# A graph network on one core: in five edge passes, how many edges are expanded by one-hot products and how many are gathered row by row

### Which function is being tuned?

```
h   = leaky(x @ W1 + b1) @ W2 + b2                  # per node
e   = leaky(edge_attr @ We1 + be1) @ We2 + be2      # per edge, 32 -> 64 -> 64
msg = h[src] * e * dot_scale
agg = segment_sum(msg, dst)
x   = layernorm(x + agg * res_w) * ln_g + ln_b
```

### What does the change do?

Two numbers that lay out a hybrid pass, and a third: `cell_strips` goes from 25 to 35, `cell_turn` from 8 to 4 (`cell_rest` stays at 3).

```diff
-        self.cell_strips, self.cell_rest, self.cell_turn = 25, 3, 8
+        self.cell_strips, self.cell_rest, self.cell_turn = self.strips, 3, 4
         self.cell_turns = (self.cell_strips - self.cell_rest) // 2
         self.cell_far = self.groups - self.cell_strips * (W // G)
         self.cell_rest_far = self.cell_far - self.cell_turns * self.cell_turn
```

### What did one profiled run look like?

The page is one execution under the profiler, slowest core; times in us unless marked ns, Lnnn a source line. Parts: engine busy times, 40 slices in busy tenths (PEclk is TensorE's granted clock), DMA queues, the critical chain, the costliest instruction groups (busy, mean ns, idle before and its releaser), DMA issues. The chain is left out here.

```text
span 21435.5 us, 385420 instructions
## 1 busy us (share of the span) xinstructions
PE 13504.4 (63%) x124067; PEld 11403.1 (53%) x124067; DVE 9802.8 (46%) x18585; ACT 5857.0 (27%) x11169; POOL 9834.1 (46%) x10022
## 2 busy tenths in 40 slices
PE   0344444557556656666777677767777776777465
PEld 0222223556446655565666566656656665666465
DVE  8444545446861211212555555555555455554313
ACT  0000000112553333333333333333333333333233
POOL 0455554662754344343444444444444444444342
PEclk9555565555678877777888788888988897888677
DMA  2211111111654344343333233323323332333343
GB/s 80 43 40 39 39 40 39 52 52 49 212 190 117 107 117 115 109 116 102 82 82 85 60 83 83 81 64 85 87 62 83 81 87 61 82 85 79 86 115 89
DMA packets 1281223, 1800.52 MB, mean 84 GB/s; under 512 B 558054, under 2 KB 817510, under 8 KB 1279974
## 3 DMA queue, kind: packets, MB, share of 16 engines
q1 hardware_dynamic: 978113, 1423.30, 22.5%
q0 software_dynamic: 296960, 327.11, 7.8%
q10 hardware_dynamic: 5040, 35.13, 0.4%
HBM read 1475.83 MB, written 308.76 MB: 83 GB/s over the span
## 5 line engine op out<-in xcount | busy, mean ns | idle before, releaser
L1163 POOL DMA_INDIRECT rows_buf<-feature_table,idx_buf x4320 | 4408.7, 1021 | 4727.7 <-DMA idx_buf<-src_idx 3116.0
L886 POOL DMA_INDIRECT rows_buf<-feature_parts,idx_buf x2176 | 2058.5, 946 | 2854.2 <-PE banks L941 1890.4
L928 PE MATMUL banks<-sums_space,tmp 128*128 128x192 bf16 x13720 | 2110.7, 279 | 1581.0 <-issue 1074.8
L898 ACT ACTIVATE sums_space<-banks 128x384 bf16<-128x384 f32 x3920 | 1642.3, 454 | 3278.1 <-PE banks L915 2357.4
L1243 PE MATMUL banks<-table_parts,tmp 128*128 128x64 bf16 x36750 | 1652.4, 202 | 1383.4 <-issue 1248.0
L928 PEld LDWEIGHTS banks<-sums_space,tmp 128*128 128x128 fp8e4 x13720 | 1473.3, 138 | 1827.6 <-issue 1805.9
L915 PE MATMUL banks<-table_parts,tmp 128*128 128x192 bf16 x13720 | 2087.1, 276 | 297.8 <-DMA tmp<-one_hots 280.0
L1243 PEld LDWEIGHTS banks<-table_parts,tmp 128*128 128x128 fp8e4 x36750 | 1421.6, 104 | 1588.7 <-issue 1582.5
L735 POOL DMA_INDIRECT rows_buf<-attention_table,idx_buf x1664 | 1575.0, 947 | 1438.0 <-DVE parts L1465 884.0
L1219 PE MATMUL banks<-attr_buf,params 128*128 128x256 f32 x5660 | 1907.9, 458 | 355.0 <-issue 180.5
L1314 DVE TENSOR_TENSOR onehot<-banks,early 128x448 f32<-128x448 f32 x875 | 545.5, 623 | 3349.2 <-remote 1308.5
(11 more groups left out here) (395 smaller groups left out, 21625.1 us busy)
## 6 DMA issues: line engine op xcount, KB each, us to landing
tmp<-one_hots SPq DMA_DIRECT2D x1855, 448.0 KB
attr_buf<-cell_attr SPq DMA_DIRECT2D x875, 128.0 KB
one_hots<-tmp SPq DMA_DIRECT2D x245, 448.0 KB
attr_buf<-attr SPq DMA_DIRECT2D x653, 128.0 KB
rows_buf<-feature_table,idx_buf POOLq DMA_INDIRECT x4320
gathered_rows<-rows_buf SPq DMA_DIRECT2D x208, 272.0 KB
rows_buf<-gathered_rows SPq DMA_DIRECT2D x208, 272.0 KB
rows_buf<-feature_parts,idx_buf POOLq DMA_INDIRECT x2176
```

The costliest lines, as they stand in the source:

```text
L886: pool.indirect_dma_start(out=far_rows[:, u, t, :], out_offset=None, in_=table3, in_offset=bass.IndirectOffsetOnAxis(ap=idx_buf[:, u, t:t ...
L898: act.activation(cell_rows[:, q, 0:width], bank[q][:, 0:width], ACT.Copy).then_inc(s_cells_sb, 1)
L928: ins = pe.matmul(bank[4 + h][:, half * 3 * D:(half + 1) * 3 * D], dst_cells[:, k, :, j, half], cell_rows[:, q, j % 2 * 3 * D:(j % 2 + 1) ...
L1163: pool.indirect_dma_start(out=edge_rows[:, u, t, :], out_offset=None, in_=table, in_offset=bass.IndirectOffsetOnAxis(ap=idx_buf[:, u, t:t ...
```

### How long did it take before?

| | us |
|---|---|
| median of 3 runs | 21405.54 |
| lowest and highest run | 21394.11, 21519.8 |
| profiled execution, first to last instruction (span) | 21435.5 |
| the profiled execution's own time | not given apart from its span |
| five hybrid passes with the four stretches between them | from 10236 to 19931 |

### Faster or slower?

Change in run time: -0.59%.

The changed kernel takes 21288.99 us (median of four runs, 21251.69 to 21325.08), the kernel before 21399.83 us beside it (four runs, 21373.76 to 21519.8). The ratio is 0.9941, with a 95% interval of 0.992 to 0.9962: 111 us less, half a per cent. That is a real gain (81 to 171 us by the interval) and a little less than half of the 239 us forecast. The profiled run took 21325.08 us, with a span of 21323.4 us, 112 us under the span of before, so the two traces can be subtracted from each other.

A forecast was written before the change was run, and what follows sets the result against it. It took PE as the bound, slowed beside gathers: per pass 70 near units (+310 us), 40 fewer far units (-370), 5 branches (+12), 47.8 us less; five passes -239 us from 21405.5 give 21,167 us, range 20,930 to 21,640.

The forecast's parts named there:

- slow stretch: Hybrid passes: PE starts fewer instructions while POOL gathers, costing 6.5 us per gathered group beyond a far unit's own 2.66.
- Work without gathers: Per hybrid pass: 70 more near units (+310 us), 40 fewer far units' own work at 2.66 us, 5 more branches (+12 us).
- Gathers: Per hybrid pass: 40 gathers fewer, each giving back its slow stretch; -263.7 us.
- Two mixes: Loop and part behind it: far units at 9.20 and 9.32 us, near units at 4.43, so two prices describe both.
- the sum: Five hybrid passes, each 47.8 us shorter, -239 us in all: 21,167 us; chance 0.50.
- I take the value of the hybrid loop itself: Changed loop: each remaining far unit keeps the old loop's 9.20 us, as the same gather of the same rows.
- the branch: End of each loop turn: PE's sequencer held 3.6 us, 2.44 us of it idle; 5 more a pass, +12 us.
- A near unit for less: Hybrid passes: near unit 4.27 us, far unit 9.49 us, 68.5 us less a pass, 21,063 us; chance 0.15.
- A near unit at 4.95: Hybrid passes: near unit 4.95 us, far unit 8.29 in the loop and 8.77 behind, 21,505 us; chance 0.20.
- Each remaining gather's stretch grows: Where far units are sparse: 10.53 us per far unit, 21,616 us; point of decision 9.91 us; chance 0.11.
- The issue time belongs to PE's instructions: PE in hybrid passes: fewer gathers save no issue time, work and branches are added, 22,485 us; chance 0.04.
- the marks set for the trace: Changed profile: turn 101 us, part behind 130, PE clock 0.9 or above, POOL near 0.33, issue time down over a quarter.

The follow-up runs named there:

- e2: The kernel before (25 near strips) without the indirect DMAs of the hybrid passes, far units running on zero rows: 17897.54 us.
- e1: The changed kernel (35 near strips) without the indirect DMAs of the hybrid passes, far units running on zero rows: 18989.27 us.
- e4: The changed kernel with loop turns of 16 strips and 32 far units, 2 turns a pass in place of 16: 20970.63 us, ratio 0.9785 to the kernel before.
- e13: The kernel before with its loop written out, one turn of 22 strips and 88 far units a pass, on another chip: 21932.97 us, ratio 0.9931.
- e14: The changed kernel with its loop written out, one turn of 32 strips and 64 far units a pass, on another chip: 21360.54 us, ratio 0.9674.
- e5: The changed kernel with each indirect DMA of the hybrid passes replaced by a plain one from POOL, 128 consecutive rows of 256 bytes: 18956.66 us.

### Why was the prediction right or wrong?

The mechanism was right: a near unit at PE's own 4.43 us takes the place of a far unit with a slow stretch beside it, and a gather that is not made gives its stretch back. Faster by 0.5% lies within 1%, a case that had 0.42 of the chance against 0.45 for faster. The size was off by 128 us, over half the forecast gain. Prices of a gather, each a difference between a kernel with gathers and the same kernel without:

| place | before | after |
|---|---|---|
| loop, us per gather | (138.08 - 89.42) / 8 = 6.08 | (104.72 - 77.58) / 4 = 6.79 |
| behind the loop | (279.4 - 141.2) / 16 = 8.6 | no gather (98.5 with, 98.1 without) |
| whole pass | (1828.8 - 1129.4) / 108 = 6.48 | (1804.0 - 1340.9) / 68 = 6.81 |

1129.4 and 1340.9 us are the passes of e2 and e1. Per pass, then:

- **Work without gathers**: +211.5 us (1340.9 - 1129.4), where near units, far units' own work and branches were forecast at 310.1 - 40 x 2.66 + 12.2 = +215.9. This term was right in sum, in part by luck: the branches cost some 21 us more (16 x 4.9 - 11 x 4.1 us, where 12.2 were forecast), and the waits for ACT that e2 has and e1 hardly has make up for it (11 x 2.0 us).
- **Gathers**: -236.3 us (463.1 after, 699.4 before) where -47.8 - 215.9 = -263.7 was forecast. Here is the miss: 27.4 us, less the 4.4 us of the line above, are the 23 us by which the pass fell short.

**The step that failed** is "Two mixes, 0.57 and 0.95 far units to a near one, agree within 0.12 us, so the two prices describe both." The price was put on a far unit, but it belongs to a gather in flight, and POOL runs four groups ahead. Behind the loop of before there were 16 gathers beside 20 far units, so 9.32 us per far unit was the average of 16 that cost 8.6 us more each and 4 that cost nothing. (That part also starts with some 5 us of its work done, which lowers the 9.32.) The agreement was chance: the prices are 6.08 and 8.6, not one. The step hid two errors of opposite sign in the changed kernel. A turn is 3.46 us longer than forecast, +52 us over 15 turns; the part behind the loop is 31.8 us shorter, because no gather is left in it; the opening turn gives the rest of the 23 us. The wrong carrier alone moves time from one stretch to another and leaves the sum as it is: with every gather at 6.48 us a pass gains 40 x 6.48 - 211.5 = 47.7 us. What the sum missed stands in "I take the value of the hybrid loop itself, since it is the same gather of the same rows": the price did not stay. The 68 gathers that remain cost 6.81 us each, and 68 x 0.33 = 22.4 us is nearly the whole miss.

The second mis-sized term is the branch. It was taken as PE's 2.44 us of idle time; with the clock's fall behind it, it is 4.9 us in the changed kernel (e1, e4). Of the 3.46 us by which a turn is longer than forecast, 2.5 are the branch, and 1.0 are its four gathers at 6.79 us and not 6.54. For the kernel before, the branch is some 4.1 us without gathers (e2) and about 3.2 with them (e13, on another chip), so perhaps a part of it falls into time in which a gather holds PE back anyway. That would lift the old loop's 6.08 by 0.1 us only.

**Why a remaining gather costs 6.8 us and one of before 6.5, and one behind the old loop 8.6, stays open.** On the chip of e13 and e14, with no branch taken, the loops of the two mixes show no such difference, 7.1 us in both; so the runs don't show that fewer gathers make each of them dearer. Few gathers per unit of time are not the reason: behind the old loop there was one every 17.5 us (279.4 / 16), in the old loop one every 17.3.

The rivals:

1. *A near unit for less* fell: 4.43 us between two expansions, not 4.27.
2. *A near unit at 4.95* fell the same way. The turn of 104.72 us is the 105 that the prediction would have read as this rival, and the part behind the loop, at PE clock 1.00 with 98.5 us, is what excludes it. The stretch that the price came from was merely not steady.
3. *Each remaining gather's stretch grows* had the right sign on the chip of the result, at 6.81 us and not 7.87; its reason, that sparse far units make it grow, is not shown (e13, e14). By the prediction's own terms the far unit of the loop is (104.72 - 62.02 - 2.44) / 4 = 10.07 us, beyond its point of decision at 9.91; the change still gained, since that rival, like the sum, priced the part behind the loop per far unit. Had that part taken the 130.3 us forecast, 32 us a pass more, the kernel would be slower than before by 7 us a pass. The right direction was to that extent luck.
4. *The issue time belongs to PE's instructions* fell: e1 has all 51,450 products and no issue time but its branches.

Of the marks set for the trace: PE's clock in the first loop is 0.89, a shade under the 0.9 set; POOL's share is 479.13 / 1559.80 = 0.31. Issue time in the first pass, over all of PE's lines, fell from 438 to 289 us, by a third. Two of the prediction's readings are a little off, and nothing hangs on them: DVE is busy for 51% of the old loop and not half or less, and PE's rates with and without a fetch differ three to four times. The one wrong reading that the marks would have allowed is the turn: 105 named rival 2, and only the part behind the loop tells it from dearer gathers.

The Trainium skill, "Runtime: NRT & Kernel Launch", section "Instruction fetch mechanics", says that a taken branch to a target outside what is at hand must wait for its code, and that fetching in sequence is mostly hidden. The runs agree with both: 4.2 us for a branch whose body is brought in again and 0.2 us where it isn't, and e5, with 975 such packets, shows no issue time but at its branches. PE's waits there, over 14 of them (L1240 here is L1243 of the changed kernel):

```profile
PE banks L1240 <- issue: 42.9, 14, 3.6
```

Of an indirect DMA's effect on PE, which was the larger thing, the section says nothing, and the prediction was right to take the trace's side.

### What carries over to other kernels?

Count a cost by what makes it: here gathers in flight, which run four groups ahead of the units, so a stretch's far units and its gathers are two numbers. Two stretches that agree on an average price don't show that the price is one; a kernel with the cause taken out, before and after, does. A branch in a loop whose body must be brought in again costs its wait and then the clock; a longer body with fewer turns (e4) won 1.6 percentage points over the change alone.

### What had not been expected of the hardware

- That gathers slow PE was in the traces of before; that only the indirect form does it was not known. PE waits for none of the data, yet eight indirect DMAs cost it 6 to 9 us, and eight plain ones with the same packets cost nothing (77.33 against 104.72 us a turn, e5). The gathers of the other passes are indirect DMAs too, 2176 at L886 and 1664 at L735; whether they cost the same was not tried.
- 3.40 us of idle PE behind a branch lowers the granted clock from 1.00 to 0.64 over the next four microseconds, and 1.5 us more are lost.
- A loop body whose expansions have 14 products and not 42 keeps its code: 112 instruction packets against 971.
- Two chips differ by 3% on one and the same kernel: 21,400 and 22,093 us.
